# Four-layer sequence model: the third attention two chunks later, its turns in another PSUM bank

## The chip, the cores and the metric

The kernel runs on one core of one Trainium2 chip. The metric is the device time of one launch in microseconds (us); the time given for a kernel is the median of its runs.

## The reference

The input is 16 sequences of 256 tokens of width 128. Four layers follow, each of an attention and an expert block, both with a layer norm ahead and a residual behind:

```
for l in 0..3:
    x = x + attention_l(layernorm(x))
    x = x + experts_l(layernorm(x))
```

The parts that matter here are the expert block of layer 2 and the attention and routing of layer 3:

```
# experts of layer 2: 4 experts of 512, each a relu block; a token mixes up to 4 of them by a weight w_i
h = relu(x @ W1[e] + b1[e]);  y[e] = h @ W2[e] + b2[e];  out = sum_i w_i * y[expert of step i]
# attention of layer 3: a recurrence along the 256 tokens, in closed form
peak_t = max(peak_{t-1} + w, k_t);  den_t, num_t = scans of the scaled exponentials
out = sigmoid(r) * (e1 * num + e2 * v) / (e1 * den + e2);  x = x + out @ Wo
# routing of layer 3: sigmoid, distance to a centre, exp of the distance inside a zone, else the best two of 8
```

## The kernel before

The function `flow` runs everything behind the first attention as one stream. The tokens are 8 groups of 512 columns. TensorE (PE) walks over 520 chunks, one expert slice for one group each: 8 x 33 of layer 0, 8 x 8 of layer 1, 8 x 16 of layer 2 (here E2, chunks 328 to 455) and 8 x 8 of layer 3 (E3, chunks 456 to 519). A pass of the loop over the chunk number `at` is called a slot here. In a slot PE does first the side steps that are due, then `gate_up(at)` (three matmuls into bank G0 or G1, in turn), then `down(at - 5)` into an expert bank. In E2, ScalarE (ACT) applies bias and relu to each G bank (`activate`, L1389), and this frees the bank for the chunk after next. Every fourth chunk closes an expert; VectorE (DVE) scales it by its mask and sums (`expert`, L1495 to L1508). The fourth of a group gives `y_features`.

The side steps belong to the layer norms, the routing and the attentions. Each has an offset in tables written by hand (`MOE_STEPS`, `ATT_STEPS`); `place` adds it to the slot at which its group ends. Every engine runs its own list, sorted by these positions, and its queue is strictly in order: a step that waits holds up all that stand behind it. In E2, beside the experts of group g+1, there run the closing of E2's group g, the third attention (A3, `("att", 3)`) of group g-1 and the routing that A3's group g-2 feeds. A3 of group 0 still overlaps the end of the second attention (A2); A3 of groups 6 and 7 runs mostly in E3.

The steps that matter, by name:

- the closing, for E2 and for A3 alike: `y_turn` (PE turns the block's output to token order; for A3 the matmul with Wo, L940), `add` (DVE adds it to x and takes statistics, L1458, L1465), `moments` (DVE), `rstd` (GpSimd, called POOL, L1834, L1839), `normalize` (DVE, L1484, writes `xn_tokens`), `x_turn` (PE turns that back, L956), `hi` (ACT, L1228) and `lo` (DVE, L1513), which split it into two parts for the matmuls
- A3: `project` and `receptance` (PE, L100 to L102, into banks B0 and B1, `flow_side` in the trace), `peaks` and `arguments` (DVE, L1704 to L1714), `exponent` (POOL, L1851), `exponentials` (ACT, L1363), `products` (POOL, L1858, L1860), `den` and `num` (DVE scans, L1724, L1730), `numerator` (POOL, L1865, L1866), `quotient_0` (three DVE operations, L1738 to L1741) and `quotient_1` (reciprocal and product, L1745, L1750)
- zone routing: `affinities` (PE, then ACT's sigmoid, L1319), `choose_0` (DVE, four small operations, L1636 to L1640), `distances` (ACT, two exponentials that wait for `choose_0`, L1324, L1325), `choose`, `choose_1`, `choose_2` (DVE; `choose` waits for `distances`), `weights` (PE turns them, L1064; ACT copies; SyncE writes rows to DRAM, from which E3's masks are loaded)

A PSUM bank is claimed in PE's program order: `claim` waits for the event that the bank's last user named with `until`. The bank T (`turn` in the trace) serves the expert blocks' `y_turn` (free at `add`) and `x_turn` (free at `lo`), and `affinities` and `weights` of the routing. A3's two turns use B1, which also takes `project`'s second and `receptance`'s result.

Of the kernel before, what the change touches and what calls it, by code (L numbers as in the profile page):

```python
# [5 lines left out]
F32 = mybir.dt.float32  # L6
F32R = mybir.dt.float32r
BF16 = mybir.dt.bfloat16
ALU = mybir.AluOpType
# [9 lines left out]
GT = GROUP // P  # L19
# [70 lines left out]
def lo_hi(k, g):  # L90

    def view(t, shift=0):
        v = t[:, bass.ds(g * GCOLS, GCOLS)].rearrange("p (b s) -> p b s", b=GB)
        return v[:, :, 1 + shift:1 + shift + SEQ]
    return view
# [524 lines left out]
class Plan:  # L620
# [50 lines left out]
    def place(self, kind, l, g, off):  # L671

        host = self.hosts[l if kind == "moe" else l - 1]
        if (kind, l) in (('moe', 0), ('att', 1)):
            shift = 0
        else:
            shift = DIRECT_LAG - DOWN_LAG
        at = host.first + (g + 1) * host.chunks + off + shift
        edge = self.hosts[1].first + 11
        if (kind, l) == ("att", 1) and at >= edge:  # L680
            if off < 44:
                return edge + (at - edge) * 0.62 + (6.2 if g == 7 else 0)
            post = self.hosts[1].first + (17, 33)[g - 6]
            return post + off - 44 if off <= 52 else post + 12 + (off - 54) * 0.85
        return at
# [29 lines left out]
def post_steps(at):  # L715

    return {"pe": ((at + 1, "y_turn"), (at + 6, "x_turn")), "act": ((at + 7, "hi"),),
            "dve": ((at + 2, "add"), (at + 3, "moments"), (at + 4.4, "normalize"), (at + 8, "lo")), "pool": ((at + 3.5, "rstd"),), "sp": ()}


def joined(*tables):

    return {engine: sum((tuple(t.get(engine, ())) for t in tables), ()) for engine in ("pe", "act", "dve", "pool", "sp")}
# [18 lines left out]
        "dve": ((13.6, "features"), (15, "sums"), (19, "state"), (23, "divide"), (41, "choose_0"), (42, "choose")),  # L742
        "sp": ((47, "rows"),)}),
    3: joined(post_steps(24.5), {
        "pe": ((12, "project"), (13, "receptance"), (34, "affinities"), (45, "weights")),
        "act": ((13, "values"), (16, "exponentials"), (17, "receptance"), (35, "affinities"), (37, "distances"),
                (46, "weights")),
        "dve": ((13, "peaks"), (14, "arguments"), (14.5, "receptance"), (18, "den"), (19, "num"), (21, "quotient_0"),
                (22, "quotient_1"), (36, "choose_0"), (39.5, "choose"), (40.5, "choose_1"), (41.5, "choose_2")),
        "pool": ((15, "exponent"), (17, "products"), (20, "numerator")),  # L750
        "sp": ((47, "rows"),)}),
}
# [2 lines left out]
def flow(k, io, first_at):  # L755
# [10 lines left out]
    with ExitStack() as st:  # L766
# [7 lines left out]
        for h, first in ((1, 0), (2, 8), (3, 24)):  # L774
            moe = hosts[h].moe
# [57 lines left out]
        peak, num, den = (k.at(f"flow_at3_{n}", [P, GB, SEQ + 1], F32, spot + 2080 * i) for i, n in enumerate(("peak", "num", "den")))  # L833
# [15 lines left out]
        B0, B1 = (Bank(k.ps(f"flow_side{i}", stack=st)) for i in range(2))  # L849
        B2, B3 = U  # L850
        T = Bank(k.turn)
# [57 lines left out]
        def b_tile(at):  # L909
            return B[(at - first) % B_RING]  # L910

        def turn_bank(kind, l):
            return T if kind == "moe" or l == 1 else (B0, B1)[l - 2]

        def route_of(l):
            return s.route if l == 0 else hosts[l].moe.route
# [5 lines left out]
        def x_tile(g, j):  # L922
            return k.x[:, g * GT + j, :]

        def by_batch(t):
            return t.rearrange("p (b s) -> p b s", b=GB)

        with nc.Block() as block:
            @block.tensor
            def _(pe):  # L930
                def y_turn(kind, l, g):
                    n = plan.turn[kind, l, g]
                    bank = turn_bank(kind, l)
                    if (kind, l) == ("att", 1):
                        attend_1(g, bank)
                    elif (kind, l) == ("att", 3):
                        pe.wait_ge(ev["out_done"], g + 1)
                        out = bank.claim(pe)
                        for j in range(GT):
                            last = pe.matmul(out[:, j * P:(j + 1) * P], out3[:, j * P:(j + 1) * P], a["wo_t"], start=True, stop=True)  # L940
                        last.then_inc(ev["y_turned"], 1)
                    else:
                        pe.wait_ge(ev["y"], plan.fill[kind, l, g] + 1)
                        out = bank.claim(pe)
                        for j in range(GT):
                            last = pe.transpose(out[:, j * P:(j + 1) * P], k.yT[:, j * P:(j + 1) * P], k.ident[:, :])
                        last.then_inc(ev["y_turned"], 1)
                    bank.until(ev["x_done"], n + 1)

                def x_turn(kind, l, g):  # L950
                    n = plan.norm[kind, l, g]
                    bank = turn_bank(kind, l)
                    pe.wait_ge(ev["xn"], n + 1)
                    out = bank.claim(pe)
                    for j in range(GT):
                        last = pe.transpose(out[:, j * P:(j + 1) * P], k.xn[:, j, :], k.ident[:, :])  # L956
                    last.then_inc(ev["xn_turned"], 1)
                    bank.until(ev["lo"], n + 1)
# [77 lines left out]
                def attend_1(g, bank):  # L1036
                    pe.wait_ge(ev["v_done"], g + 1)
                    out = bank.claim(pe)
                    for b in range(GB):
                        pe.wait_ge(ev["pT_done"], g * GB + b + 1)  # L1040
                        pe.matmul(out[:, 2 * b * P:(2 * b + 1) * P], PT[:, b, 0:128], V[:, 2 * b, :], start=True, stop=True)
                        pe.matmul(out[:, (2 * b + 1) * P:(2 * b + 2) * P], PT[:, b, 128:256], V[:, 2 * b, :], start=True, stop=False)
                        last = pe.matmul(out[:, (2 * b + 1) * P:(2 * b + 2) * P], PT[:, b, 256:384], V[:, 2 * b + 1, :],
                                         start=False, stop=True)
                    last.then_inc(ev["y_turned"], 1)
# [158 lines left out]
                def step(name, kind, l, g):  # L1204
                    if name == "y_turn":
                        y_turn(kind, l, g)
                    elif name == "x_turn":
                        x_turn(kind, l, g)
                    elif name == "affinities":
                        affinities(l, g)  # L1210
                    elif name == "weights":
                        weights(l, g)
                    else:
                        side[l][name](g)
# [12 lines left out]
            def _(act):  # L1227
                copy = lambda out, src: act.activation(out, src, ACT.Copy)  # L1228

                def split_first(c):  # L1230
                    s.wait_load(act, c)
                    for raw, hi, _ in s.pieces(c):
                        last = copy(hi, raw)
                    last.then_inc(ev["hi_split"], 1)
# [20 lines left out]

                def hi(kind, l, g):
                    act.wait_ge(ev["xn_turned"], plan.norm[kind, l, g] + 1)
                    copy(lo_hi(k, g)(k.xh), by_batch(turn_bank(kind, l).psum[:, :])).then_inc(ev["hi"], 1)

                def shells(g):  # L1260
                    act.wait_ge(ev["shell_psum"], g + 1)
# [178 lines left out]
            def _(dve):  # L1440
                def split_first(c):
                    dve.wait_ge(ev["hi_split"], c + 1)
                    for raw, hi, lo in s.pieces(c):
                        last = dve.tensor_tensor(lo, raw, hi.bitcast(F32), ALU.subtract)
                    last.then_inc(ev["lo_split"], 1)
# [8 lines left out]
                def add(kind, l, g):  # L1454
                    n = plan.turn[kind, l, g]
                    x = k.x[:, g * GT:(g + 1) * GT, :]
                    dve.wait_ge(ev["y_turned"], n + 1)
                    dve.tensor_tensor(x, x, turn_bank(kind, l).psum[:, :].rearrange("p (j d) -> p j d", j=GT), ALU.add)\  # L1458
                       .then_inc(ev["x_done"], 1)
                    if (kind, l) == ("moe", 3):  # L1460
                        return
                    dve.wait_ge(ev["x_done"], n + 1)
                    dve.memset(k.tick_norm[:, :], 0.0)
                    for j in range(GT):
                        last = dve.bn_stats(k.stats[:, j, :], x_tile(g, j))  # L1465
                    last.then_inc(ev["stats"], 1)
# [43 lines left out]
                def lo(kind, l, g):  # L1510
                    view = lo_hi(k, g)
                    dve.wait_ge(ev["hi"], plan.norm[kind, l, g] + 1)
                    dve.tensor_tensor(view(k.xl), by_batch(turn_bank(kind, l).psum[:, :]), view(k.xh).bitcast(F32), ALU.subtract)\  # L1513
                       .then_inc(ev["lo"], 1)

                def lengths(g):
# [1422 lines left out]
```

## Time and profile before

| | |
|---|---|
| median of 3 runs | 1829.5 us (1829.09 to 1834.1) |
| profiled execution, its own time | 1830.18 us |
| its span, first to last instruction | 1828.5 us |
| PE busy | 1638.8 us (90%) |
| DVE busy | 1295.1 us (71%) |
| ACT busy, POOL busy | 879.4 us (48%), 620.7 us (34%) |
| mean granted PE clock, share of full | 0.959 |

Matmuls overlap, so the distance from one start to the next says more than a duration. The busy shares are means over stages that differ. The whole of E2 with A3 lies between about 1340 and 1640 us of the span.

### The profile page before, as it was taken

What the parts mean: (1) busy time and instruction counts of PE and PEld (TensorE: products, weight loads), DVE (VectorE), ACT (ScalarE), POOL (GpSimd) and SP (SyncE); (2) the same over time, 40 slices, a digit from 0 to 9 for tenths busy, and PEclk for the clock granted to TensorE, in tenths of its full rate; (3) what the DMA queues carried; (4) which work ended last, traced back from release to release, by engine and by line L of the source; (5) the groups of instructions that cost most, each with busy time, mean ns of one, the idle gap of its engine ahead of it and who ended that gap; (6) DMA issues with size and microseconds to landing.
All of it is one profiled execution on the core that took longest, in us unless ns stands there. A gap on an engine that the chain in (4) does not pass through costs nothing.

```text
span 1828.5 us, 25149 instructions
## 1 busy us (share of the span) xinstructions
PE 1638.8 (90%) x7956; PEld 1247.3 (68%) x7956; DVE 1295.1 (71%) x3066; ACT 879.4 (48%) x1662; POOL 620.7 (34%) x609
## 2 busy tenths in 40 slices
PE   6989997699999999999999988989888888887899
PEld 6979996577777777776777655666655555554565
DVE  5552446587778787878777867887557888877765
ACT  3612414565555555555555555455534444452432
POOL 3840302356554545554545432221011222210100
PEclk9989978699999999999999999999999999989999
DMA  5002002496333333333334472231001010112233
GB/s 90 1 1 26 1 1 44 108 200 151 93 99 90 98 92 98 92 94 93 93 97 117 107 194 72 70 96 40 24 13 35 24 30 24 53 40 67 85 104 93
DMA packets 131636, 134.83 MB, mean 74 GB/s; under 512 B 57106, under 2 KB 75794, under 8 KB 131506
## 3 DMA queue, kind: packets, MB, share of 16 engines
q1 hardware_dynamic: 121360, 132.29, 27.5%
q10 hardware_dynamic: 10146, 0.94, 0.5%
q8 instruction: 65, 1.06, 0.2%
q14 instruction: 65, 0.53, 0.1%
HBM read 127.87 MB, written 5.31 MB: 73 GB/s over the span
## 4 chain that ended last, share of the span: by engine, by line
PE 43%; DVE 18%; issue 10%; ACT 8%; DMA 2%; SPq 2%; POOL 2%; DVEq 0%; POOLq 0%; ACTq 0%
PE flow_G L100 4%; PE flow_G L102 4%; PE flow_G L101 4%; PE ypsum L1198 3%; PE flow_U L100 2%; PE flow_U L101 2%; PE flow_U L102 2%; DVE flow_phi L1549 2%; PE ypsum L100 2%; PE ypsum L101 2%; PE ypsum L102 2%; DVE flow_a L1774 2%; DVE flow_a L1780 2%; PE flow_U L1179 2%; PE ypsum L1179 1%
## 5 line engine op out<-in xcount | busy, mean ns | idle before, releaser
L1873 POOL TENSOR_TENSOR flow_alo<-flow_a,flow_ahi 128x512 fp32r<-128x512 f32 x264 | 341.0, 1293 | 330.3 <-ACT flow_ahi L1228 329.6
L100 PE MATMUL flow_G<-xn_hi,flow_hi 128*128 128x512 f32 x520 | 279.3, 537 | 37.9 <-DVE flow_a L1774 21.2
L1774 DVE TENSOR_TENSOR flow_a<-flow_G,flow_mask 128x512 f32<-128x512 f32 x256 | 175.5, 685 | 124.5 <-ACT flow_G L1394 109.8
L1394 ACT ACTIVATE flow_G<-flow_G 128x512 f32<-128x512 f32 x256 | 149.0, 582 | 154.7 <-PE flow_G L102 154.3
L1228 ACT ACTIVATE flow_ahi<-flow_a 128x512 fp32r<-128x512 f32 x264 | 165.5, 627 | 99.0 <-DVE flow_a L1780 97.8
L1780 DVE TENSOR_TENSOR flow_a<-flow_U,flow_a 128x512 f32<-128x512 f32 x296 | 204.7, 692 | 9.9
L101 PE MATMUL flow_G<-xn_lo,flow_hi 128*128 128x512 f32 x520 | 209.0, 402 | 0.0
L102 PE MATMUL flow_G<-xn_hi,flow_lo 128*128 128x512 f32 x520 | 208.6, 401 | 0.0
L100 PEld LDWEIGHTS flow_G<-xn_hi,flow_hi 128*128 128x128 f32 x520 | 100.3, 193 | 108.1 <-issue 46.0
L100 PE MATMUL flow_U<-xn_hi,flow_hi 128*128 128x512 f32 x328 | 133.5, 407 | 12.2 <-DVE flow_a L1780 9.8
L101 PE MATMUL flow_U<-xn_lo,flow_hi 128*128 128x512 f32 x328 | 131.5, 401 | 0.0
L102 PE MATMUL flow_U<-xn_hi,flow_lo 128*128 128x512 f32 x328 | 131.4, 401 | 0.0
L101 PEld LDWEIGHTS flow_G<-xn_lo,flow_hi 128*128 128x128 f32 x520 | 100.2, 193 | 37.7 <-issue 29.2
L102 PEld LDWEIGHTS flow_G<-xn_hi,flow_lo 128*128 128x128 f32 x520 | 99.6, 192 | 24.2
L100 PE MATMUL ypsum<-flow_ahi,flow_hi 128*128 128x512 f32 x264 | 104.6, 396 | 1.6 <-ACT y_features L1228 1.6
L101 PE MATMUL ypsum<-flow_alo,flow_hi 128*128 128x512 f32 x264 | 104.4, 395 | 0.0
L102 PE MATMUL ypsum<-flow_ahi,flow_lo 128*128 128x512 f32 x264 | 103.1, 391 | 0.0
L1834 POOL TENSOR_TENSOR ln_var<-ln_moments,eps 128x4 f32<-128x4 f32 x48 | 10.3, 215 | 266.8 <-DVE ln_moments L1475 266.8
L1389 ACT ACTIVATE flow_a<-flow_G,ffn_b 128x512 f32<-128x512 f32 x64 | 43.9, 685 | 106.2 <-PE flow_G L102 106.2
L100 PEld LDWEIGHTS flow_U<-xn_hi,flow_hi 128*128 128x128 f32 x328 | 62.3, 190 | 39.8 <-DVE flow_a L1780 20.3
L1389 ACT ACTIVATE flow_b<-flow_G,ffn_b 128x512 f32<-128x512 f32 x64 | 43.9, 685 | 91.1 <-PE flow_G L102 91.1
L1484 DVE TENSOR_SCALAR xn_tokens<-x,ln_moments,ln_rstd 128x128 f32<-128x128 f32 x192 | 75.9, 458 | 12.8 <-POOL ln_rstd L1839 12.1
(559 smaller groups left out, 3910.0 us busy)
## 6 DMA issues: line engine op xcount, KB each, us to landing
flow_mask<-mask_rows_top SPq DMA_DIRECT2D x512, 128.0 KB, 3.1
flow_mask<-mask_rows_top SPq DMA_DIRECT2D x64, 256.0 KB, 3.6
flow_mask<-mask_rows_zone SPq DMA_DIRECT2D x64, 256.0 KB, 3.2
flow_step_masks<-mask_rows_steps SPq DMA_DIRECT2D x32, 256.0 KB, 3.2
x<-in_L_attn_x SPq DMA_DIRECT2D x8, 256.0 KB, 5.4
flow_raw<-in_L_ffn_expert_gate_k SPq DMA_DIRECT2D x16, 128.0 KB, 3.8
flow_raw<-in_L_ffn_expert_up_k SPq DMA_DIRECT2D x16, 128.0 KB, 3.7
flow_raw<-in_L_ffn_expert_down_k SPq DMA_DIRECT2D x16, 128.0 KB, 4.3
```

Source lines behind the costliest of these rows:

```text
L100: pe.matmul(out, w_hi, x_hi, start=start, stop=False)
L101: pe.matmul(out, w_hi, x_lo, start=False, stop=False)
L102: return pe.matmul(out, w_lo, x_hi, start=False, stop=stop)
L1179: pe.matmul(out[:, :], h.moe.raw[:, h.n_down, c, :], b_tile(at)[:, :], start=(c % 4 == 0), stop=(c % 4 == 3)).then_inc(ev["down_done"], 1)
L1198: pe.matmul(k.ypsum[:, :], h.moe.raw[:, h.n_down, c, :], b_tile(at)[:, :], start=(c == 0), stop=(c == h.chunks - 1)).then_inc(ev["down_don ...
L1228: copy = lambda out, src: act.activation(out, src, ACT.Copy)
L1389: act.activation(b_tile(at)[:, :], gate, how, **kw).then_inc(ev["r_done"], 1)
L1394: act.activation(gate, gate, ACT.Silu).then_inc(ev["r_done"], 1)
L1484: last = dve.tensor_scalar(k.xn[:, j, :], x_tile(g, j), k.moments[:, j, 0:1], k.rstd[:, j:j + 1], ALU.subtract, ALU.mult)
L1774: dve.tensor_tensor(out, G[at % 2].psum[:, :], weight, ALU.mult).then_inc(ev["t_done"], 1)
L1780: dve.tensor_tensor(out, U[at % 2].psum[:, :], out, ALU.mult).then_inc(ev["a_done"], 1)
L1873: pool.tensor_tensor(alo[i][:, :], acts[i][:, :], ahi[i][:, :].bitcast(F32), ALU.subtract)\
```

## The change

A3 of groups 0 to 5 gets later positions: two slots, or 2.9 for offsets between 25 and 33 (its closing, from `y_turn` to `lo`). For these groups its `y_turn` and `x_turn` use bank T in place of B1. For all groups, `affinities`, its sigmoid, `choose_0`, `distances`, `choose`, `choose_1` and `choose_2` get later offsets (by 3, 3, 3, 2, 1, 1 and 1) and `quotient_0` one of 21.5 in place of 21. With both together the DVE list of an E2 group's closing is, before, `expert` 3, `num`, `choose_0`, `add`, `quotient_0`, `moments`, `quotient_1`, `expert` 0, `normalize`, `choose`; and after, `expert` 3, A3's `lo`, `den`, `add`, `num`, `moments`, `expert` 0, `normalize`, `quotient_0`, `quotient_1`, `choose_0`, `choose`, `lo`. No instruction is added or taken out.

```diff
     def place(self, kind, l, g, off):
         host = self.hosts[l if kind == "moe" else l - 1]
+        if (kind, l) == ("att", 3) and g < 6:
+            off += 2.9 if 25 < off < 33 else 2
...
     3: joined(post_steps(24.5), {
-        "pe": ((12, "project"), (13, "receptance"), (34, "affinities"), (45, "weights")),
-        "act": ((13, "values"), (16, "exponentials"), (17, "receptance"), (35, "affinities"), (37, "distances"),
+        "pe": ((12, "project"), (13, "receptance"), (37, "affinities"), (45, "weights")),
+        "act": ((13, "values"), (16, "exponentials"), (17, "receptance"), (38, "affinities"), (39, "distances"),
                 (46, "weights")),
-        "dve": ((13, "peaks"), (14, "arguments"), (14.5, "receptance"), (18, "den"), (19, "num"), (21, "quotient_0"),
-                (22, "quotient_1"), (36, "choose_0"), (39.5, "choose"), (40.5, "choose_1"), (41.5, "choose_2")),
+        "dve": ((13, "peaks"), (14, "arguments"), (14.5, "receptance"), (18, "den"), (19, "num"), (21.5, "quotient_0"),
+                (22, "quotient_1"), (39, "choose_0"), (40.5, "choose"), (41.5, "choose_1"), (42.5, "choose_2")),
...
-        def turn_bank(kind, l):
-            return T if kind == "moe" or l == 1 else (B0, B1)[l - 2]
+        def turn_bank(kind, l, g):
+            return B0 if (kind, l) == ("att", 2) else B1 if (kind, l) == ("att", 3) and g >= 6 else T
```

The other lines of the diff pass the group to `turn_bank` where `y_turn`, `x_turn`, `hi`, `add` and `lo` name the bank.

## Rows read from the trace of the kernel before

**Rows 1.** PE's waits from 1100 to 1830 us: total us, times, longest.

```profile
PE turn L956 <- DVE xn_tokens L1484: 27.1, 6, 5.1
```

**Rows 2.** Windows between starts of E2's output turns: busy us of each engine, clock, DMA.

```profile
1421.71:1463.42 41.71, 35.43 (x134) 23.14 (x135) 33.58 (x80) 17.90 (x28) 9.50 (x9) 0.96 0.08 26
...
1546.92:1588.63 41.71, 35.88 (x134) 23.60 (x135) 33.56 (x80) 17.90 (x28) 9.49 (x9) 0.92 0.13 39
```

**Rows 3.** The same view, one period earlier, and from 1588.63 us on.

```profile
1384.15:1421.71 37.56, 35.79 (x150) 23.56 (x151) 28.82 (x66) 19.36 (x28) 9.48 (x9) 1.00 0.11 29
1588.63:1656.38 67.75, 55.06 (x197) 35.80 (x198) 57.17 (x127) 31.86 (x43) 12.87 (x13) 0.92 0.18 51
```

**Rows 4.** PE in order of time, from A3's output turn to E2's sixteenth down matmul.

```profile
1396.59 1.06 PE L940 MATMUL flow_side<-flow_raw_consts,flow_at_out 128*128 128x128 f32 x8
...
1398.65 0.80 PE L100 MATMUL flow_G<-xn_hi,flow_hi 128*128 128x512 f32 x1
...
1400.21 0.80 PE L100 MATMUL flow_G<-xn_hi,flow_hi 128*128 128x512 f32 x1
...
1416.64 0.57 PE L100 MATMUL turn<-router_hi,xn_hi 128*128 128x8 f32 x1
...
1418.30 0.48 PE L100 MATMUL flow_G<-xn_hi,flow_hi 128*128 128x512 f32 x1
...
1419.08 1.02 PE L1179 MATMUL flow_U<-flow_b,flow_raw_late 128*128 128x512 f32 x2
```

**Rows 5.** DVE in order of time, the closing of E2's group 3.

```profile
1461.85 0.75 DVE L1495 SCALAR_TENSOR_TENSOR flow_expert_part<-flow_U,ffn_b,flow_step_masks 128x512 f32<-128x512 f32 x1 [2.06 <-PE flow_U L1179]
...
1463.25 1.27 DVE L1730 TENSOR_TENSOR_SCAN flow_at_num<-flow_at_args,flow_at_sv 128x256 f32<-128x256 f32 x2
...
1464.77 1.12 DVE L1637 TENSOR_SCALAR flow_zone_parts<-flow_affinity 128x32 f32<-128x32 f32 x1
...
1467.21 0.67 DVE L1458 TENSOR_TENSOR x<-x,turn 128x512 f32<-128x512 f32 x1
...
1468.71 0.68 DVE L1738 TENSOR_TENSOR flow_at_most<-flow_at_args,flow_at_den 128x512 f32<-128x512 f32 x1
...
1475.14 0.75 DVE L1495 SCALAR_TENSOR_TENSOR flow_experts_sum<-ypsum,ffn_b,flow_step_masks 128x512 f32<-128x512 f32 x1
1475.80 1.11 DVE L1484 TENSOR_SCALAR xn_tokens<-x,ln_moments,ln_rstd 128x128 f32<-128x128 f32 x4
```

**Rows 6.** POOL in order of time, the same closing.

```profile
1464.66 1.18 POOL L1865 TENSOR_TENSOR flow_at_sv<-flow_at_args,flow_at_num 128x512 f32<-128x512 f32 x1 [3.79 <-DVE flow_at_num L1730]
1465.92 1.32 POOL L1866 TENSOR_TENSOR flow_at_sv<-flow_at_sv,flow_at_ov 128x512 f32<-128x512 f32 x1
1471.34 0.20 POOL L1834 TENSOR_TENSOR ln_var<-ln_moments,eps 128x4 f32<-128x4 f32 x1 [4.09 <-DVE ln_moments L1475]
1471.62 1.02 POOL L1839 TENSOR_TENSOR ln_rstd<-ln_var,half_neg 128x4 f32<-128x4 f32 x1
```

**Rows 7.** ACT in order of time, the same closing.

```profile
1465.49 1.28 ACT L1324 ACT_TABLE_LOAD   x1
1467.32 0.23 ACT L1324 ACTIVATE flow_zone_exps<-flow_zone_parts 128x32 f32<-128x32 f32 x1 [0.55 <-DVE flow_zone_parts L1640]
```

**Rows 8.** DVE in order of time: `choose`, and `choose_0` with POOL idle.

```profile
1435.10 0.19 DVE L1646 TENSOR_TENSOR flow_zone_parts<-flow_zone_exps,flow_zone_parts 128x32 f32<-128x32 f32 x1
...
1438.37 0.17 DVE L1590 TENSOR_SCALAR flow_total_weight<-flow_sum 128x4 f32<-128x4 f32 x1
...
1757.79 0.17 DVE L1636 TENSOR_SCALAR flow_zone_parts<-flow_affinity 128x32 f32<-128x32 f32 x1
...
1758.43 0.19 DVE L1640 SCALAR_TENSOR_TENSOR flow_zone_parts<-flow_zone_parts 128x32 f32<-128x32 f32 x1
```

**Rows 9.** DVE in order of time: a `normalize` and a `den`, each beside work on POOL.

```profile
1103.74 2.07 DVE L1484 TENSOR_SCALAR xn_tokens<-x,ln_moments,ln_rstd 128x128 f32<-128x128 f32 x4
...
1457.49 2.31 DVE L1724 TENSOR_TENSOR_SCAN flow_at_den<-flow_at_args 128x256 f32<-128x256 f32 x2 [1.15 <-ACT flow_at_args L1363]
```

More of the change, by code:

```diff
@@ L932, in y_turn @@
                     n = plan.turn[kind, l, g]
-                    bank = turn_bank(kind, l)
+                    bank = turn_bank(kind, l, g)
                     if (kind, l) == ("att", 1):
@@ L951, in x_turn @@
                     n = plan.norm[kind, l, g]
-                    bank = turn_bank(kind, l)
+                    bank = turn_bank(kind, l, g)
                     pe.wait_ge(ev["xn"], n + 1)
@@ L1257, in hi @@
                     act.wait_ge(ev["xn_turned"], plan.norm[kind, l, g] + 1)
-                    copy(lo_hi(k, g)(k.xh), by_batch(turn_bank(kind, l).psum[:, :])).then_inc(ev["hi"], 1)
+                    copy(lo_hi(k, g)(k.xh), by_batch(turn_bank(kind, l, g).psum[:, :])).then_inc(ev["hi"], 1)
                 def shells(g):
@@ L1457, in add @@
                     dve.wait_ge(ev["y_turned"], n + 1)
-                    dve.tensor_tensor(x, x, turn_bank(kind, l).psum[:, :].rearrange("p (j d) -> p j d", j=GT), ALU.add)\
+                    dve.tensor_tensor(x, x, turn_bank(kind, l, g).psum[:, :].rearrange("p (j d) -> p j d", j=GT), ALU.add)\
                        .then_inc(ev["x_done"], 1)
@@ L1512, in lo @@
                     dve.wait_ge(ev["hi"], plan.norm[kind, l, g] + 1)
-                    dve.tensor_tensor(view(k.xl), by_batch(turn_bank(kind, l).psum[:, :]), view(k.xh).bitcast(F32), ALU.subtract)\
+                    dve.tensor_tensor(view(k.xl), by_batch(turn_bank(kind, l, g).psum[:, :]), view(k.xh).bitcast(F32), ALU.subtract)\
                        .then_inc(ev["lo"], 1)
```

## The prediction, made before the changed kernel was run

> **What bounds the kernel now.** I read the table of waits of PE first, because PE is the engine with the least idle time. Between 1100 and 1830 us its largest wait, 27.1 us in six pieces of up to 5.1, is that of E2's `x_turn` for `normalize` [rows 1]. These six are what the change is aimed at. Then the windows: between E2's output turns of groups 2 and 6 (starts at 1421.71 and 1588.63) lie four periods of the same length, 166.92 us or 41.73 each; the first and the last are in [rows 2]. In each DVE is busy 33.6 us and PE is granted 0.92 to 0.96 of its clock. Of one period's length neither engine's own work is the whole: a period is a loop through both, and what counts is the chain.
>
> Then the order of time on DVE. Before, an E2 group closes so: `expert` 3 starts at 1461.85; then `num`, `choose_0`, and only at 1467.21 `add`; behind it from 1468.71 to 1475.14 `quotient_0`, `moments` and `quotient_1` (6.43 us), `expert` 0, and at 1475.80 `normalize` [rows 5]. So `normalize` starts 13.95 us after `expert` 3, and PE, which has five slots to fill meanwhile, stands still. The 6.43 us of quotients and a slow `choose_0` are what the norm waits for.
>
> **The change, part by part.** Nothing is added, so everything is a question of order. I build the new period from two legs and compare it with 41.73.
>
> *Leg one: from the start of `expert` 3 to A3's `y_turn`.* A3's `y_turn` now claims T, and T is free only when `lo` of E2's group is done. The new DVE list makes `lo` wait for all of this, start to start: `expert` 3 1.40 (1461.85 to 1463.25); A3's `lo`, an operation on 512 columns as `add`'s first, 0.6 to 0.7 (0.67); `den`, of the form of `num`, 1.3; `add` with its statistics 1.50; `num` 1.30 [rows 5]. `moments` (under 0.5 by the place left in rows 5) and `expert` 0 (0.66) run beside POOL, because POOL's list has `numerator` ahead of `rstd`, and now `numerator` gets its `num` only after `add`. It takes 1464.66 to 1467.24, 2.58 us, and `rstd` 1471.34 to 1472.64, 1.30 [rows 6]: 3.9 with the hand-over. Then `normalize` 1.0 (1.11 for four with its tail), and now the quotients behind it, 6.1 (6.43 less `moments`). So far 1.4 + 0.65 + 1.3 + 1.5 + 1.3 + 3.9 + 1.0 + 6.1 = 17.15.
>
> Now comes what takes the place of the stall. `choose_0` stands behind `quotient_1` on DVE, and ACT's `distances` stand in the very slot of `choose_0`, slot 11 of the group, ahead of `activate` of chunk 11 and of `hi`. ACT is in order; its table is loaded early (1.28), then it waits for DVE [rows 7]. So it stands from about slot 11 until `choose_0` is done, 0.9 (1757.79 to 1758.62 with POOL idle [rows 8]), and the two exponentials, some 0.45 with hand-overs [rows 7]. Queued behind them: `activate` 11, which frees a G bank; so PE is held at `gate_up` 13, two slots on. In time from PE's `y_turn` (which starts 1.6 behind `expert` 3): slots 6 to 10 and the `affinities` take 5 x 1.56 + 1.66 + 0.4 = 9.9 [rows 4]; `x_turn` finds `xn_tokens` ready at 17.15 - 6.1 - 1.6 = 9.5, so the old wait is gone. `gate_up` 13 is due at 9.9 + 0.5 + 3.1 = 13.5, and `activate` 11 ends at 17.15 + 1.35 + 0.7 - 1.6 = 17.6: a new wait of 4.1 us. Behind `distances` `choose` needs 3.27 (1435.10 to 1438.37) [rows 8], then `lo` 0.7, so leg one is 17.15 + 0.9 + 0.45 + 3.27 + 0.75 = 22.5, and PE waits again at `y_turn`, 1.7 us after one slot.
>
> To this come clashes between POOL and DVE. In [rows 5] an operation of `choose_0` takes 1.12 where it takes 0.17 with POOL idle [rows 8]; `den` took 2.31 beside `products` against 1.27 of `num` [rows 9, 5]. After the change `choose_0` is free of them, but A3's exponentials end near `expert` 3, so `products` (two operations) fall on the last add of `expert` 3 and on `den`: 0 to 1.7 us. I take 1.2, since `den` paid 1.04 in the same company. Leg one 23.7 (22.5 to 24.2).
>
> *Leg two: from A3's `y_turn` to the next `expert` 3.* Here PE is the chain. Before, from 1396.59 to the end of the sixteenth down at 1420.10 were 23.5 us, with ten slots and one `affinities` [rows 4]. After, `y_turn` stands three slots later (3 x 1.56 = 4.7) and the `affinities` (1416.64 to 1418.30, 1.66) lie in leg one: 17.2. `normalize` of A3 now stands behind `peaks` and so beside POOL's `exponent`; such a `normalize` took 2.07 where one alone takes 1.11 [rows 9, 5]. Its `x_turn` has little slack left: 0 to 1 us of wait, I take 0.5. Leg two 17.7 (17.2 to 18.2).
>
> *The clock.* The old stall was followed by 1.2 GHz in part of each period, 0.92 to 0.96 in the mean [rows 2]. The two new waits, 4.1 and 1.7 us, can do the same; much of it falls into the slot between them, which has 1.7 us to spare. 0 to 1 us, I take 0.3.
>
> New period: 23.7 + 17.7 + 0.3 = 41.7 (39.7 to 43.4), against 41.73. Four of them: 0 (-8 to +7). The six waits of rows 1 go, and about as much comes back at two other places.
>
> *A rule of the Trainium skill.* The row says that a small DVE operation waited until POOL's was over (1464.77 + 1.12 = 1465.89, POOL's end 1465.84) [rows 5, 6]. "SBUF — State Buffer", section "Who interferes with whom", says that VectorE and GpSimd share a port pair as an exclusive lock, and that whoever comes second stands still for the whole instruction, for operations with two SBUF inputs too. The trace agrees at this row. By that rule all clashes above come at full size, leg one 24.2 and leg two 18.2, and the four periods together would cost 4 us and not 0.
>
> *The first period* (1384.15 to 1421.71, 37.56 us [rows 3]) has A2's small route in the place of the zone route: leg one 23.7 less 4.6 (`choose_0`, exponentials, `choose`), plus some ten operations of 0.19 [rows 8], 21.0; with leg two 38.7, +1.1. A2's last `x_turn` must now wait for A3's `arguments` in bank B0 some 3 us longer, but the output turn behind it waits for A3's first exponentials and `expert` 3 as before, so 0 (0 to 1.5). *The end* (1588.63 on): group 6 isn't shifted, so its `project` fills PE's wait ahead of group 5's `y_turn`; in E3 the routing moves by one to three slots, and SyncE's rows keep their place for groups 6 and 7 and come two slots later before that, 12 or more slots ahead of their masks. -0.5 (-2.5 to +2). SyncE and the DMAs are thus off the path; without that cover a mask would be late by two slots.
>
> Sum: 0 + 1.1 - 0.5 = +0.6, on the profiled execution's 1830.18 us (span 1828.5) 1830.8; the median stands 0.7 lower: 1830.1, say 1830. Own range of this case: 1824 to 1836.
>
> **The rivals.** *Faster:* the waits don't come back in full. For it: the free end of every bound, 39.7 a period, -8 us, and DVE's 33.6 of work leave room below [rows 2]. If the five stalls of 5.1 us and the first of 1.7 [rows 1] went with nothing in their place it would be 1829.5 - 27 = 1802. Against it: ACT's place in order. The middle is a period of 38.5: 4 x 3.2 + 1 = 14 less, 1816. It decides below a period of 40.2.
>
> *Slower:* the port clashes at all three places in every period, and a clock at 1.2 GHz behind each of the two waits. Place: last add of `expert` 3, `den`, A3's `normalize`. Price: leg one 24.2, leg two 18.2, clock 1: 43.4, +1.7 x 4 = 7, the first period +3, the end +1: 1840.5. For it: all three companies are in the rows. Against it: they need the ends to fall within a microsecond. It decides above a period of 42.9.
>
> *The change doesn't do what it says:* `normalize` still late, because `rstd` waits behind `numerator`. Then the old wait stays beside the new ones; but the sum has that hand-over in it, with 0.4 us to spare, so this is part of the slower case.
>
> **How the numbers follow.** 0.3% is 5.5 us; less can't be told from no change here. No change 0.52, faster 0.25, slower 0.23. The range takes in the free end and the middle of the faster case, and the slower one's price: 1814 to 1841 leaves about 0.1 on each side.
>
> **What would show it.** Right: PE's wait at E2's `x_turn` for `xn_tokens` falls from 5.1 to under 1 us; a wait of 3 to 5 us at `flow_G` ended by ACT's L1389 comes in, once a period; L940 writes `turn` and waits up to 2 us for `xn_lo`; ACT's `flow_zone_exps` wait 4 to 7 us for `flow_zone_parts` in place of 0.55; `choose_0` takes 0.8 in all. Starts of E2's output turns stay 41 to 43 us apart. Wrong: if ACT doesn't stand at `distances` and no wait at `flow_G` appears, the faster case holds; if A3's `x_turn` waits over 1 us for `xn_tokens` and `y_features` comes late, the slower one.

## The result, and the profile after

The changed kernel takes 1849.9 us (median of 4 runs, 1845.0 to 1850.9) against 1831.8 for the kernel before on the same chip: a ratio of 1.0095 [1.0077, 1.0112], so 0.95% slower, some 17 us. The prediction said 1830 (1814 to 1841). The profiled execution, 1845.0, is the fastest of the four, so the parts read from its trace add up to less, 14.8 us. Lines of the code stand two higher than before (L956 is L958, L1389 is L1391).

First PE's waits (total us, times, longest), the view of [rows 1].

```profile
PE flow_G L100 <- ACT flow_a L1391: 18.7, 6, 4.1
...
PE turn L948 <- DVE xn_lo L1515: 12.0, 7, 4.9
...
PE turn L100 <- DVE x L1460: 4.2, 2, 2.9
...
PE turn L942 <- DVE xn_lo L1515: 2.5, 5, 1.6
...
PE turn L958 <- DVE xn_tokens L1486: 1.8, 6, 0.3
```

The old wait fell from 27.1 us to 1.8. In its place stand ACT's place in order (18.7, six times) and bank T (`xn_lo`, 12.0 and 2.5). The longest wait for T, 4.94 us, is that of E3's first output turn, where the kernel before waited 1.69. The line `turn L100 <- x` was no step of the prediction: it is the `affinities` waiting for an `add`. Next the windows, as in [rows 2, 3], from one start of E2's output turn to the next; the last one runs from group 6's in E2 to group 6's in E3.

```profile
1384.25:1423.71 39.46, 35.11 (x138) 22.03 (x139) 28.29 (x66) 19.10 (x28) 10.63 (x10) 1.00 0.11 32
1423.71:1466.51 42.80, 36.71 (x135) 23.07 (x135) 32.95 (x80) 18.70 (x29) 10.40 (x11) 0.92 0.08 25
...
1549.47:1592.15 42.68, 37.34 (x134) 23.56 (x135) 32.24 (x80) 17.89 (x27) 9.09 (x10) 0.92 0.14 38
1592.15:1828.98 236.83, 200.71 (x722) 131.74 (x723) 166.25 (x353) 89.54 (x129) 23.49 (x23) 0.93 0.26 77
```

The kernel before had this for the last stretch:

```profile
1588.63:1814.14 225.51, 193.07 (x711) 126.40 (x711) 168.28 (x351) 88.56 (x128) 22.76 (x22) 0.95 0.27 81
```

The spans differ by 14.8 us. From the output turn of group 1 on it divides so: the first period +1.9 (39.46 against 37.56), four periods +1.5 (168.44 against 166.92), and this last stretch, called the tail from here on, +11.3. Against the kernel before, the loss is not where the change was aimed; what hides in the +1.5 is shown by the last runs below. Of the tail's +11.3, 2.9 lie ahead of E3's first output turn (1675.01, before 1668.54) and 8.4 behind it. That larger part is in E3, in PE's order of time:

```profile
1675.01 0.93 PE L948 MATMUL turn<-ident,y_features 128*128 128x128 f32 x4 [4.94 <-DVE xn_lo L1515]
...
1708.08 0.60 PE L948 MATMUL turn<-ident,y_features 128*128 128x128 f32 x4
...
1713.80 0.24 PE L100 MATMUL turn<-router_hi,xn_hi 128*128 128x8 f32 x1 [2.87 <-DVE x L1460]
...
1716.98 1.91 PE L1200 MATMUL ypsum<-flow_a,flow_raw_late 128*128 128x512 f32 x2
```

E3's output turn of group 1 takes T at slot 478; the `affinities` of A3's group 6 now stand at 479, directly behind it, and claim the same bank. DVE comes to the `add` that frees it only at 1712.98, behind `num` and four products of E3 (not shown). PE waits 2.87 us, and then two downs take 1.91 where they take 1.02: the granted clock, 1.00 from 1708.08 to 1713.80, is 0.73 in the 5.1 us behind. Group 7 meets the same claim at slot 495 (1766.30, 1.35 us). On ACT the routing of group 6 looks so:

```profile
1716.72 1.28 ACT L1321 ACT_TABLE_LOAD   x1
...
1718.32 1.28 ACT L1391 ACT_TABLE_LOAD   x1
...
1720.60 1.28 ACT L1326 ACT_TABLE_LOAD   x1
1724.36 0.23 ACT L1326 ACTIVATE flow_zone_exps<-flow_zone_parts 128x32 f32<-128x32 f32 x1 [2.47 <-DVE flow_zone_parts L1642]
...
1724.72 1.28 ACT L1391 ACT_TABLE_LOAD   x1
```

`distances` hold ACT for 2.47 us, as `choose_0` stands behind the quotients, and four table loads lie between 1716.72 and 1726.00. But this is hardly new. The kernel before has four loads too (1698.88 to 1708.20), and its `distances` wait almost as long:

```profile
1706.55 0.23 ACT L1324 ACTIVATE flow_zone_exps<-flow_zone_parts 128x32 f32<-128x32 f32 x1 [2.19 <-DVE flow_zone_parts L1640]
```

For group 7 the wait is 1.01 against 0.52. What is plainly new in E3 are the two claims of T and the low clock behind them.

In E2, one period of DVE, POOL and ACT, the views of [rows 5 to 8]:

```profile
1505.29 0.75 DVE L1497 SCALAR_TENSOR_TENSOR flow_expert_part<-flow_U,ffn_b,flow_step_masks 128x512 f32<-128x512 f32 x1 [1.37 <-PE flow_U L1181]
1506.07 1.22 DVE L1510 TENSOR_TENSOR y_features<-flow_experts_sum,flow_expert_part 128x512 f32<-128x512 f32 x1
...
1507.82 1.74 DVE L1726 TENSOR_TENSOR_SCAN flow_at_den<-flow_at_args 128x256 f32<-128x256 f32 x2
1509.48 0.66 DVE L1460 TENSOR_TENSOR x<-x,turn 128x512 f32<-128x512 f32 x1
...
1516.18 1.12 DVE L1486 TENSOR_SCALAR xn_tokens<-x,ln_moments,ln_rstd 128x128 f32<-128x128 f32 x4 [2.02 <-POOL ln_rstd L1841]
...
1522.77 0.69 DVE L1752 TENSOR_TENSOR flow_at_out<-flow_at_sv,flow_at_rneg 128x512 f32<-128x512 f32 x1
1523.38 0.17 DVE L1638 TENSOR_SCALAR flow_zone_parts<-flow_affinity 128x32 f32<-128x32 f32 x1
...
1527.90 0.69 DVE L1515 TENSOR_TENSOR xn_lo<-turn,xn_hi 128x512 fp32r<-128x512 f32 x1
```

```profile
1512.36 1.18 POOL L1867 TENSOR_TENSOR flow_at_sv<-flow_at_args,flow_at_num 128x512 f32<-128x512 f32 x1 [3.94 <-DVE flow_at_num L1732]
...
1515.12 1.02 POOL L1841 TENSOR_TENSOR ln_rstd<-ln_var,half_neg 128x4 f32<-128x4 f32 x1
```

```profile
1524.25 0.23 ACT L1326 ACTIVATE flow_zone_exps<-flow_zone_parts 128x32 f32<-128x32 f32 x1 [4.63 <-DVE flow_zone_parts L1642]
```

And three waits of PE in it, at places where the four periods of the kernel before have none:

```profile
1508.05 0.63 PE L948 MATMUL turn<-ident,y_features 128*128 128x128 f32 x4 [1.24 <-DVE xn_lo L1515]
...
1525.23 0.80 PE L100 MATMUL flow_G<-xn_hi,flow_hi 128*128 128x512 f32 x1 [3.58 <-ACT flow_a L1391]
1528.74 1.13 PE L942 MATMUL turn<-flow_raw_consts,flow_at_out 128*128 128x128 f32 x8 [0.17 <-DVE xn_lo L1515]
```

In E2 the chain goes as foretold: `normalize` 10.9 us behind `expert` 3 in place of 13.95, quotients, `choose_0`, ACT's exponentials after 4.63 us, PE's wait at `flow_G`, `choose`, `lo`, T, A3's turn.

### The profile page after: what moved, and what is told of

The parts are those of the page before. It is cut to its first block and busy times, and to the rows that moved or that the text cites. A ratio compares the mean times of both kernels' runs of the same rounds, so it can differ in the third digit from the quotient of the medians.

```text
span 1843.3 us, 25145 instructions
## 1 busy us (share of the span) xinstructions
PE 1647.6 (89%) x7956; PEld 1249.2 (68%) x7956; DVE 1284.3 (70%) x3066; ACT 879.0 (48%) x1662; POOL 619.4 (34%) x609
## 5 line engine op out<-in xcount | busy, mean ns | idle before, releaser
L100 PE MATMUL flow_G<-xn_hi,flow_hi 128*128 128x512 f32 x520 | 277.9, 534 | 58.0 <-DVE flow_a L1776 23.8
L100 PEld LDWEIGHTS flow_G<-xn_hi,flow_hi 128*128 128x128 f32 x520 | 100.5, 193 | 127.9 <-issue 41.5
L100 PE MATMUL flow_U<-xn_hi,flow_hi 128*128 128x512 f32 x328 | 133.6, 407 | 10.1 <-DVE flow_a L1782 10.1
L100 PE MATMUL ypsum<-flow_ahi,flow_hi 128*128 128x512 f32 x264 | 104.9, 397 | 1.6 <-ACT y_features L1230 1.6
L1391 ACT ACTIVATE flow_a<-flow_G,ffn_b 128x512 f32<-128x512 f32 x64 | 43.8, 685 | 109.1 <-PE flow_G L102 109.1
L1486 DVE TENSOR_SCALAR xn_tokens<-x,ln_moments,ln_rstd 128x128 f32<-128x128 f32 x192 | 79.7, 477 | 17.6 <-POOL ln_rstd L1841 16.9
L100 PEld LDWEIGHTS flow_U<-xn_hi,flow_hi 128*128 128x128 f32 x328 | 62.7, 191 | 35.3 <-DVE flow_a L1782 20.5
L1391 ACT ACTIVATE flow_b<-flow_G 128x512 f32<-128x512 f32 x48 | 28.7, 597 | 109.0 <-PE flow_G L102 108.3
```

The costliest lines, as they stand in the source:

```text
L100: pe.matmul(out, w_hi, x_hi, start=start, stop=False)
L1391: act.activation(b_tile(at)[:, :], gate, how, **kw).then_inc(ev["r_done"], 1)
L1486: last = dve.tensor_scalar(k.xn[:, j, :], x_tile(g, j), k.moments[:, j, 0:1], k.rstd[:, j:j + 1], ALU.subtract, ALU.mult)
```

## The experiments

In the table, time is a median and the ratio is to the kernel before on the same chip. The next columns are from the profiled execution: E2's four periods (output turn of group 2 to that of group 6; before 166.92, changed 168.44) and the tail (before 225.51, changed 236.83).

| kernel | us | ratio | four periods | tail |
|---|---|---|---|---|
| e1 groups 6, 7 old | 1837.1 | 1.0054 [1.0032, 1.0075] | 168.38 | 226.98 |
| e2 affinities of 6, 7 old | 1841.1 | 1.0080 [1.0056, 1.0103] | 171.51 | 232.56 |
| e3 distances later | 1855.9 | 1.0152 [1.0137, 1.0167] | 176.25 | 241.31 |
| e4 zone route ahead | 1811.0 | 0.9907 [0.9884, 0.9930] | 156.30 | 217.81 |
| e6 choose_0 ahead only | 1843.2 | 1.0083 [1.0067, 1.0098] | 176.25 | 228.70 |
| e7 choose behind only | 1828.8 | 1.0004 [0.9990, 1.0018] | 166.15 | 226.03 |
| e8 e4, peaks behind | 1812.4 | 0.9917 [0.9901, 0.9934] | 151.50 | 221.20 |
| e9 before, quotients moved | 1835.0 | 1.0032 [1.0019, 1.0045] | 170.92 | 225.98 |
| e12 e4, rstd ahead | 1816.2 | 0.9939 [0.9916, 0.9962] | 156.14 | 218.05 |
| e13 offsets only | 1829.4 | 1.0015 [1.0002, 1.0027] | 158.01 | 236.40 |
| e14 offsets, groups 0 to 5 | 1820.8 | 0.9954 [0.9930, 0.9977] | 157.96 | 224.62 |
| e15 e4 once more | 1816.2 | 0.9928 [0.9903, 0.9954] | 156.27 | 221.01 |

**Groups 6 and 7 with the old offsets** (e1, called the first kernel below). From the changed kernel:

```diff
-  ... for off, name in ATT_STEPS[l][engine]]
+  ... for off, name in (ATT_LATE if l == 3 and g >= 6 else ATT_STEPS[l])[engine]]
+ATT_LATE = ...     # the third attention's offsets of the kernel before
```

> Groups 6 and 7 take all their offsets from the table of before; groups 0 to 5 stay as changed. Theory: most of the loss comes in E3, where the later affinities of groups 6 and 7 stand directly behind E3's output turn in bank T and are held until its add, and where their choose_0 stands behind the quotients so that ACT's distances hold up activate. Then the changed kernel's growth of 11.3 us behind the start of E2's output turn of group 6 goes back to about 2, and the time falls by 8 to 12 us, to 1838 to 1842. Rival: the loss is made in E2 by the shift and by bank T, and what shows in E3 is only its delayed effect (a later start, a lower clock): then the time stays at 1847 or above.

Measured 1837.1, a little less than expected. The tail, then the stretch between E3's output turns of groups 1 and 4, here and in the changed kernel (clock third from the end):

```profile
1590.65:1817.63 226.98, 194.94 (x722) 127.91 (x723) 166.78 (x353) 89.59 (x129) 23.19 (x23) 0.95 0.27 80
...
1706.56:1778.61 72.05, 61.11 (x234) 39.12 (x233) 57.34 (x125) 26.71 (x42) 4.51 (x4) 1.00 0.33 99
```

```profile
1708.08:1789.96 81.88, 69.48 (x246) 45.78 (x245) 56.98 (x125) 28.41 (x43) 4.79 (x4) 0.90 0.29 88
```

The tail lost 9.85 us of its excess and the four periods stayed (168.38), so the offsets of groups 6 and 7 make 9.85 of its 11.3, and the rival is out. Nearly all of it falls into that stretch, 81.88 us against 72.05; 1.3 of it is group 6's `affinities`, which now stand inside (1713.80 to 1715.14). The two waits of 2.87 and 1.35 us are under half of it, and the granted clock is 0.90 against 1.00 (0.95 and 73.98 us in the kernel before): a lower clock behind the waits is likely a good part of the rest. The size is known to a few us only, as two executions of one kernel (e4 and e15) differ by 3.2 in the tail.

**Only their affinities old.** As above, but of groups 6 and 7 only `affinities` (34) and its sigmoid (35) go back.

> Of groups 6 and 7 only the affinities (PE 34, the sigmoid 35) go back; their distances, choose_0 and choose keep the later offsets. Theory (bank T's claim is the larger part of the loss in E3): the two waits for add at the affinities (2.87 and 1.35 us in the changed kernel) go, and with the low clock behind them 4 to 7 us: 1843 to 1846. Rival (the place of choose_0 behind the quotients and ACT's distances make the loss): less than 2 us, 1848 or above.

Measured 1841.1: below the expected range, but the interval overlaps those of the changed kernel and of e1, so the time alone doesn't tell. In the trace both waits at the `affinities` are gone, and the tail is 232.56, 4.3 us less than in the changed kernel and 5.6 more than in e1; the stretch between E3's output turns of groups 1 and 4 is 76.20. This is no clean split: with the `affinities` early and `choose_0` late, ACT now stands 7.29 us at group 6's `distances`, where the changed kernel has 2.47 and e1 2.19. So bank T's claim has a part, some 4 us by one profiled execution of each; whether the later `choose_0` costs anything beside it in the changed kernel is not shown. The opposite split was not tried: with the old `choose_0` ahead of the `add` and the `affinities` behind it, DVE and PE would wait for each other. Nor was the shift with T tried under the old offsets.

**ACT's distances two slots later.**

```diff
-        "act": (... (38, "affinities"), (39, "distances"),
+        "act": (... (38, "affinities"), (41, "distances"),
```

> As the changed kernel, but ACT's distances stand two slots later for all groups, behind hi of E2's group. Theory (the chain of a period is quotients, choose_0, distances, choose, lo, then bank T and A3's output turn): the waits of PE at flow_G (six, 3.6 to 4.1 us) fall below 1 us each, and A3's output turn waits 3 to 5 us for xn_lo in place of 0.2 to 1.6; E2's output turns stay 41 to 43 us apart and the time is 1846 to 1854. Rival (ACT's place in order alone sets the period): 3 us less in each of five periods, 1832 to 1838.

Measured 1855.9, slower even than the theory's range; PE's waits:

```profile
PE turn L942 <- DVE xn_lo L1515: 24.3, 5, 6.0
...
PE flow_G L100 <- ACT flow_a L1391: 0.2, 1, 0.2
```

The wait at `flow_G` is gone and stands at A3's turn. So a period is set by the chain to `lo`; ACT's wait was its early sign, not its cause. The chain has not grown: from E2's output turn to A3's are 20.70 us (1507.88 to 1528.58), as in the first kernel. The loss is behind it, 23.37 us to E2's next turn in place of 20.72, as in e6 below.

**The zone route ahead** (e4, the zone-ahead kernel). The first kernel, and for groups 0 to 5:

```diff
-  (39, "choose_0"), (40.5, "choose"), (41.5, "choose_1"), (42.5, "choose_2")
+  (37.45, "choose_0"), (41.2, "choose"), (41.5, "choose_1"), (42.5, "choose_2")
```

> As the first of these kernels (groups 6 and 7 with the old offsets), and for groups 0 to 5 choose_0 goes ahead of the two quotients, directly behind normalize, and choose behind lo. Theory: distances find choose_0 done, so the waits at flow_G go, and lo no longer stands behind choose (3.3 us), so that A3's output turn finds bank T free within a microsecond or two: a period of 38 to 39.5 in place of 41.4 to 42.8, 10 to 18 us less than the first kernel, 1820 to 1830. Rival (a period is set by the closing up to normalize, by the clashes with POOL and by the clock, not by the two waits): within 3 us of the first kernel, 1836 to 1843.

Measured 1811.0, faster than both kernels by more than was expected; a second measurement (below) gave 1816.2. Two of its periods:

```profile
1459.15:1497.36 38.21, 34.27 (x134) 21.84 (x135) 32.24 (x80) 17.90 (x27) 9.09 (x10) 1.00 0.11 28
1497.36:1537.20 39.84, 35.93 (x134) 22.73 (x135) 32.26 (x80) 17.91 (x27) 9.09 (x10) 0.96 0.08 27
```

The same work in 38.2 to 40.0 us, and the difference between the two is the clock. The next two runs take its halves apart. Why its tail, too, is shorter than before (217.81, and 221.01 in e15) was not traced.

**choose_0 ahead alone.** `choose_0` at 37.45, `choose` left at 40.5, ahead of `lo`.

> One half of the zone-ahead kernel: groups 6 and 7 old, choose_0 of groups 0 to 5 ahead of the quotients, choose left ahead of lo. Theory (the chain that sets a period runs through lo and bank T; ACT's stand at distances only takes the wait earlier): the waits at flow_G go, but lo still stands behind the quotients and 3.3 us of choose, so A3's output turn waits 4 to 6 us for xn_lo: periods of 41 to 42.5 us as in the kernel with old routing for groups 6 and 7, time 1833 to 1840. Rival (ACT's place in order sets the period): 3 us less in each of four to five periods, 1820 to 1826.

Measured 1843.2, above the theory's range and far from the rival's. PE in one period, and three windows of it (clock third from the end):

```profile
1530.04 2.05 PE L951 MATMUL turn<-flow_raw_consts,flow_at_out 128*128 128x128 f32 x8 [5.59 <-DVE xn_lo L1524]
```

```profile
1523.90:1530.04 6.14, 0.55 (x2) 0.03 (x1) 5.80 (x14) 0.42 (x1) 0.00 (x0) 0.90 0.00 0
1530.04:1535.50 5.46, 5.46 (x15) 4.04 (x16) 4.79 (x23) 0.69 (x1) 0.16 (x1) 0.50 0.01 3
1535.50:1553.43 17.93, 16.40 (x62) 10.20 (x60) 10.60 (x17) 8.36 (x12) 4.93 (x5) 1.00 0.13 40
```

From E2's turn (1509.28) to A3's turn are 20.76 us; in the first kernel 20.70 (1506.55 to 1527.25). The chain is untouched, as the theory says. What it left out: the wait in one piece of 5.59 us is followed by 5.46 us at a granted 0.50, that is 1.2 GHz, and these stand behind the turn, on PE's own leg, which takes 23.39 us in place of 20.72. In the first kernel the low clock falls ahead of the turn, where PE would have waited for T anyway:

```profile
1523.74:1527.25 3.51, 3.30 (x6) 1.52 (x6) 3.27 (x10) 1.70 (x3) 0.00 (x0) 0.56 0.00 0
1527.25:1547.97 20.72, 19.19 (x75) 12.35 (x75) 15.39 (x40) 9.05 (x13) 5.09 (x5) 1.00 0.11 35
```

**choose behind alone.** `choose` at 41.2, behind `lo`; `choose_0` left at 39.

> The other half: choose behind lo, choose_0 left behind the quotients. Theory: the waits at flow_G of 3.6 us stay, lo comes 3.3 us earlier, so A3's output turn no longer waits for it; PE is the later of the two by about a microsecond: periods of 40 to 41 us, 5 to 9 us below the kernel with old routing for groups 6 and 7, 1827 to 1833. Rival (ACT's place sets the period): no gain, 1835 to 1839.

Measured 1828.8, inside the theory's range, with periods of 41.2 and one of 42.7. ACT's wait is there in full and the one for T nearly gone:

```profile
PE flow_G L100 <- ACT flow_a L1400: 18.5, 5, 4.1
...
PE turn L951 <- DVE xn_lo L1524: 1.7, 1, 1.7
```

From E2's turn to A3's are 19.96 us (1507.86 to 1527.82), 0.7 less than in the first kernel. The median is 8 us below the first kernel's (ratios of 1.0004 and 1.0054), the four periods only 2.2; where the rest lies was not traced. So neither half has the gain of both, some 23 to 26 us: with one the chain stays behind `choose`, with the other PE stays behind ACT; the two ways to A3's turn were of nearly equal length.

**Peaks behind A3's normalize.** The zone-ahead kernel with `(13, "peaks")` at 13.85 for groups 0 to 5.

> As the zone-ahead kernel, and peaks of groups 0 to 5 stand behind A3's normalize in place of ahead of it. Theory (normalize takes 2.08 us in place of 1.11 because POOL's exponent runs beside it): normalize falls to about 1.1 us, A3's lo and what follows come up to 1 us earlier, at most 1 us a period in five periods: 1806 to 1811 where the zone-ahead kernel has 1811. Rival (A3's norm has slack, or exponent coming later puts off exponentials, den and num by as much): no gain or up to 5 us slower, 1811 to 1816.

`normalize` of A3 takes 1.11 us again where beside POOL it takes 2.08, and the profiled periods are down to 37.8 us at full clock, but the median is 1812.4 against 1811.0, with intervals that overlap. In the time no gain is shown.

**Only the quotients moved.** The kernel before, groups 0 to 5:

```diff
-  (21, "quotient_0"), (22, "quotient_1"), (36, "choose_0"), ...
+  (23.45, "quotient_0"), (23.48, "quotient_1"), (36, "choose_0"), ...
```

> The kernel before, with one thing changed: quotient_0 and quotient_1 of groups 0 to 5 stand behind normalize of E2's group; A3 keeps its positions, its bank B1 and its routing. Theory (the old wait was made by the 6.4 us of quotients ahead of normalize, and A3's output turn three slots earlier now waits for them): the wait at E2's x_turn falls from 5.1 to below 1 us and a wait of 3 to 5 us at A3's output turn for the quotients takes its place; E2's output turns stay 40 to 42 us apart, 1820 to 1830. Rival (the later A3 and bank T are what the better kernel needs no part of): periods of 38 to 39.5 us as in the zone-ahead kernel, 1808 to 1816.

Measured 1835.0, outside both ranges. The wait moved as expected and nothing was won by it; a period is 42.7 us, a microsecond longer than before:

```profile
PE flow_side L949 <- DVE flow_at_out L1759: 30.4, 6, 5.5
```

Without the shift the quotients are due at A3's turn, one slot behind `x_turn`: PE waits the same 5 us there.

**rstd ahead of numerator.** The zone-ahead kernel with `(20, "numerator")` at 20.7 for groups 0 to 5.

> As the zone-ahead kernel, and on POOL numerator of groups 0 to 5 stands behind rstd of E2's group in place of ahead of it. Theory (the chain of a period runs from expert 3 through add, num, moments, rstd and normalize to the quotients and lo, and the 2.6 us of numerator are a link of it; DVE stood 2.0 us ahead of normalize): normalize starts 1.5 to 2.5 us earlier, the clashes of numerator with normalize and quotient_0 give back up to 1 us, a period is 0.5 to 2 us shorter in five periods: 1801 to 1808. Rival (the clashes give all back, or numerator becomes the late input of quotient_1): 1809 to 1814.

Measured 1816.2, no gain: the rival's side, a little above its range, and the rows say how. `normalize` here, then POOL, then `normalize` of the zone-ahead kernel:

```profile
1504.51 3.06 DVE L1495 TENSOR_SCALAR xn_tokens<-x,ln_moments,ln_rstd 128x128 f32<-128x128 f32 x4
```

```profile
1504.44 1.18 POOL L1876 TENSOR_TENSOR flow_at_sv<-flow_at_args,flow_at_num 128x512 f32<-128x512 f32 x1
1505.70 1.27 POOL L1877 TENSOR_TENSOR flow_at_sv<-flow_at_sv,flow_at_ov 128x512 f32<-128x512 f32 x1
```

```profile
1505.50 1.12 DVE L1495 TENSOR_SCALAR xn_tokens<-x,ln_moments,ln_rstd 128x128 f32<-128x128 f32 x4 [2.02 <-POOL ln_rstd L1850]
```

The 2.02 us of waiting for `rstd` became 1.94 us of a longer `normalize`, stretched by the very work that was moved out of its way. "SBUF — State Buffer" in the Trainium skill, section "Who interferes with whom", gives the shared port pair to whoever issues first for the whole instruction; the trace agrees: the second and third operation of this `normalize` start at 1505.63 and 1506.98, just behind the ends of POOL's two at 1505.62 and 1506.97.

**The offsets alone.** The change without `off += ...` in `place`, with A3 in B1:

```diff
-        if (kind, l) == ("att", 3) and g < 6:
-            off += 2.9 if 25 < off < 33 else 2
...
-  return B0 if (kind, l) == ("att", 2) else B1 if (kind, l) == ("att", 3) and g >= 6 else T
+  return B0 if (kind, l) == ("att", 2) else B1 if (kind, l) == ("att", 3) else T
```

> The change without the shift and without bank T: A3 of all groups keeps its positions and B1, only the routing's offsets and that of quotient_0 are the later ones. Theory (the later affinities stand behind the output turn in bank T, choose_0 stays ahead of normalize, and E3's routing loses as much as in the changed kernel): the old wait at E2's x_turn stays at 4 to 6 us, E2's periods are those of before or up to 1 us longer, the tail costs 8 to 11 us: 1836 to 1846. Rival (the tail's loss came from the shifted groups ahead of it): within 3 us of the kernel before, 1825 to 1832.

The time, 1829.4, lies where the rival had it, and for a reason that neither had. A period and the tail:

```profile
1418.39:1457.87 39.48, 35.65 (x134) 23.10 (x134) 32.70 (x80) 17.89 (x27) 9.46 (x9) 0.96 0.08 28
1576.40:1812.80 236.40, 200.81 (x722) 130.51 (x723) 165.60 (x351) 89.53 (x129) 22.96 (x22) 0.94 0.26 77
```

The tail costs +10.9, as the theory said. But E2's periods are 2.2 us shorter than before, not equal: with `choose_0` out of the place ahead of `add`, the wait at `x_turn` falls to at most 2.9 us. Two effects of some 9 and 11 us cancel. The changed kernel differs from this one by the shift and bank T alone, so the two together show their price: four periods of 168.44 against 158.01, a first period of 39.46 against 37.05, and a ratio of 1.0095 against 1.0015. PE's wait of up to 2.9 us at `x_turn` is gone there, and 3.6 at `flow_G` and 1.24 at E2's own output turn have come.

**The offsets for groups 0 to 5 alone**, and the zone-ahead kernel again beside it.

> The later offsets of the routing and of quotient_0 for groups 0 to 5 alone; groups 6 and 7 old, no shift, bank B1. Theory (in E2 the later routing by itself takes choose_0 out of the closing and shortens a period by 2.2 us, and all of the loss in E3 is made by groups 6 and 7): the E2 part keeps its 9 us of gain, the tail is that of before within 2 us: 1817 to 1822, about 8 to 11 us below the kernel before. Rival (the tail's loss belongs to the earlier finish of E2, a debt paid in E3 in any case): 1826 to 1831.

> The zone-ahead kernel once more, in the same company, to see what the shift and bank T are worth beside the offsets alone. Theory (both give their gain: the shift puts the quotients behind normalize, and choose_0 ahead and choose behind lo keep the waits away): 1808 to 1813, 6 to 12 us below the offsets of groups 0 to 5 alone. Rival (its gain is that of the offsets alone, the shift and T give nothing): the two within 3 us of each other.

Measured 1820.8 and 1816.2. The first is inside its range: E2's gain stays, the tail is 224.62, and the tail's loss is groups 6 and 7's alone. Beside e1, which has the shift and T in addition, the price is the same again: 168.38 against 157.96 in the four periods, 39.47 against 37.03 in the first, and a ratio of 1.0054 against 0.9954. So the changed kernel's +1.5 in E2 is a gain of 8.9 by the offsets and a loss of 10.4 by the shift with T; which of the two costs it was not separated. The second lies above its range, and the intervals overlap: that the shift and T, even with the zone route ahead, give anything beside the offsets alone is not shown. Against the kernel before the zone-ahead kernel is faster in both measurements, by 0.7 to 0.9%.

## Why the prediction was wrong, step by step

The step that failed is *the end*, put at -0.5 (-2.5 to +2): the tail measured +11.3. It followed the moved routing of groups 6 and 7 through SyncE's rows and through nothing else. But in E3 the later `affinities` stand behind an output turn in T, wait 2.87 and 1.35 us for its `add`, and the clock behind them is low. That the offsets of these two groups make the loss is shown twice: e1 takes 9.85 out of the tail, and e14 11.8 less than e13. Between E3's output turns of groups 1 and 4 the ten profiled executions with the old offsets there take 72.0 to 74.0 us, the three with the later ones (changed, e3, e13) 81.9 to 82.6, of which 1.3 are the `affinities` that moved in. How it divides between the claim, the clock and the later `choose_0` stays open. The 1.5 left in e1's tail is +3.0 ahead of E3's first output turn, which waits for `lo` in T, and -1.5 behind it; more was not traced. The bank that PE claims, weighed for E2, was not asked for again in E3, where DVE multiplies every chunk and an `add` comes late.

The rest, in order:

- *The old wait goes*: right, 27.1 to 1.8 us.
- *Leg one 23.7*: from `expert` 3 (1505.29) to A3's turn (1528.74) 23.45. The new wait at `flow_G` was put at 4.1 and was 3.6. The clash on `y_features` and `den` was put at 1.2 and was 1.0 (1.22 for 0.69, 1.74 for 1.27). The wait at A3's turn was put at 1.7 and was 0.2 in this period. Within the leg E2's output turn waits 1.24 for A3's `lo` in T, which the text saw only on DVE's list; the chain runs on DVE meanwhile.
- *Leg two 17.7*: 17.97, `normalize` at 2.08 beside `exponent` as feared, its wait 0.3.
- *The clock 0.3*: two of the four periods took 41.4 to 41.5 at 0.96, two 42.7 to 42.8 at 0.92: some 0.6 in the mean. With it the four periods came to +1.5 for 0, within -8 to +7.
- *The first period +1.1*: +1.9, with the clock at 1.00. From `expert` 3 (1382.72) over A3's turn (1402.46) to `expert` 3 (1420.87) it is 38.15 us, 19.74 and 18.41 for 21.0 and 17.7, two misses that partly cancel, and only 0.7 more than before; the rest is the wait of 1.33 at E2's output turn for A3's `lo` in T, which the sum had at nothing.
- The *slower* rival had the sign and not the place: the clashes and the clock at E2's three places did not make the loss against the kernel before. That the shift with T costs 10.4 in E2, and the new offsets pay for it, no part of the text saw: it took the change as one. The *faster* rival fell as its own text said, at ACT's place in order; e3, e6 and e7 show that ACT alone was not it, since `choose` ahead of `lo` held the other, nearly as long way. Without the shift and T a period is 39.5 (e13), on the faster rival's side of its own line of 40.2.

## What to carry to other kernels

An offset in a table that several stages share moves the step in each of them: go through the stages one by one and ask at each new place which bank the step claims, what frees it, and who stands behind it on every engine. When a stall is moved, find the second chain that ends within a microsecond of it, since taking away one of the two gives little: here nothing (e6) and 8 us (e7) of some 25 for both. Price the parts of a change singly: here the offsets of groups 0 to 5 alone were 0.5% faster than the kernel before, the whole 1% slower. And ask what runs behind a wait of PE: a low clock ahead of work that would have waited anyway is free, and the same low clock on PE's own leg costs half its length (2.7 of 5.46 us in e6).

## What was not expected of the hardware

The clock is part of a wait's price: in e6 and e3 waits of some 5.6 us at A3's turn were followed by 5.46 and 5.45 us at a granted 0.50, and PE's leg was 2.7 us longer than in e1. And in e12 four short operations of `normalize` beside two of POOL took 3.06 us for 1.12, 1.94 lost, where beside one operation of POOL they took 2.08, about 0.97 lost: here the loss went by the other engine's work.
